# A graph network on one core: the last 1375 nodes of the two averaging layers gathered instead of counted, and nodes counted in groups of five

## The chip, the core and the metric

The kernel runs on one core of a Trainium2 chip. The time is that of one execution on the device, in microseconds (us). The engines are TensorE (PE, with PEld for its weight loads), VectorE (DVE), ScalarE (ACT), GpSimd (POOL) and SyncE (SP, which only issues transfers). Each has its own instruction stream, and they meet through semaphores. The inputs here are fixed, so the graph is the same in every run.

## The reference

The graph has 6250 nodes of 128 features and 106250 edges, sorted by destination (each node also has an edge to itself). Cut to what is computed:

```python
h = relu(layernorm(x))
msg = edge_weight[:, None] * (h[dst] @ W_i + h[src] @ W_j + edge_attr @ W_e)
x = x + segment_sum(msg, dst) + h @ W_self          # layer 0

h = relu(layernorm(x))                              # layers 1 and 2
for W_l, b_l, W_r in ((W1_l, b1_l, W1_r), (W2_l, b2_l, W2_r)):
    mean = segment_sum(h[src], dst) / max(segment_sum(1, dst), 1)
    h = mean @ W_l.T + b_l + h @ W_r.T              # relu between the two
return x + log_softmax(h)
```

## The kernel before

**Layer 0: the chunk loop.** The edges are cut into 64 chunks of 1664 (13 tiles of 128). For each chunk POOL gathers the rows h[src] from a table in DRAM by 13 indirect transfers (line 449), SP loads the edges' attributes, destinations and weights (line 314), and DVE builds 13 one-hot matrices that hold the edge weight in the column of the destination (line 958). PE then multiplies rows, attributes and a matrix of ones by these one-hots in f32 (`sum_window`, line 689: 26 matmuls for rows and attributes, 13 for the ones, each of which the hardware runs as two, so 52 and 26 in the profile). The ones give the sum of the weights of each node. DVE marks the window done (line 973, which lets POOL start the gathers of the chunk after the next) and adds the three sums into accumulators (line 974). The chunks' buffers are double.

**Counting in the same loop.** Layers 1 and 2 use the unweighted graph, and their sums are done as dense products with a matrix of edge counts, which is made once, in the chunk loop. 100 nodes belong to a chunk, in 10 groups of 10. For each group 256 edge records (source block, source place in the block, destination) are loaded by small transfers (line 290, four by SP and six by ACT), DVE turns them into one-hots over 500 keys and over 128 residues (lines 1005, 1015, 1019), with one more key column for the degree (line 1025), PE multiplies the two (line 727, 20 matmuls of 128x500), ACT empties the banks (line 545) and writes the counts to DRAM (line 549).

**Between.** The weight sums are multiplied into h (line 1034), the three sums are mixed by the weights (line 619), and the rows are normalised again and turned (line 605).

**Layers 1 and 2: the two dense passes.** In each pass 14 blocks of 450 nodes ("supers") are worked. Of each, the counts (5625 KB) are loaded into one of two rings, and PE runs 98 matmuls of 128x450 in f16 (line 761: 49 source blocks, each as a high and a low half), and one matmul for the degrees (line 758), from which DVE makes the reciprocal (lines 1071, 1073). DVE scales the sums (line 1076). Between supers PE mixes the finished parts. POOL has no work in the passes.

**Order.** Every engine's stream is written out by hand, in one block for each engine, and pace is set by semaphores: `rows_used` gates the gathers, `hot_ready` the window, `ghot_ready` and `staged_n` the counting, `ring_in` and `super_read` the supers. A test of the data (`fast_row`) chooses between the dense passes and a general path; with these inputs the dense passes run.

Of the kernel before, what the change touches and what calls it, by code (L numbers as in the profile page):

```python
# [5 lines left out]
P = 128  # L6
NODES, EDGES, FEATS = 6250, 106250, 128
BLOCKS = -(-NODES // P)
# [18 lines left out]
GEDGES = GTILES * P  # L27
HALVES = 2 * CHUNKS
SUPER = 9
SNODES = SUPER * HNODES  # L30
SUPERS = 2 * STEPS

SEGMENTS = ((0, 2), (2, 4), (4, 6), (6, 7))

POINTS = CHUNKS * GROUPS // P
# [4 lines left out]
SLOTS = 12  # L40
LATE = STEPS - 2
DEG_AT = 3 * UNROLL + 1
SCALE_1 = 2048.0
assert STEPS * UNROLL == BLOCKS and CHUNKS % 2 == 0 and CHUNKS * GROUPS * GROUP >= NODES
assert GCOLS <= 512 and SUPERS * SUPER <= HALVES and SUPERS * SNODES >= NODES and SCALE_1 * P ** 0.5 < 65504
assert 2 * SNODES >= UNROLL * P and SUPERS * SNODES <= ACC
# [4 lines left out]
def gnn_program(nc, x, src, dst, dst_lines, edges, weights, biases, out):  # L51
# [7 lines left out]
    src_v = src.rearrange("(c p j) -> c p j", p=P, j=TILES)  # L59
    dst_v = dst.rearrange("(c p j) -> c p j", p=P, j=TILES)  # L60
# [6 lines left out]
    table_v = [t.rearrange("(t p) f -> p t f", p=P) for t in table]  # L67

    record = scratch("record", ((PADDED + GEDGES) * RECORD,))
# [5 lines left out]
    with ctx:  # L75
# [10 lines left out]
        GW = GCOLS + P  # L86
        h_all = sb("h_all", [P, max(BLOCKS * FEATS, GROUPS * GTILES * GW // 2)])
        h_sb = h_all[:, 0:BLOCKS * FEATS].rearrange("p (t f) -> p t f", f=FEATS)

        halves = h_all[:, 0:BLOCKS * FEATS].bitcast(f16).rearrange("p (t h f) -> p t h f", t=BLOCKS, h=2)  # L90
# [5 lines left out]
        REGION = max(GATHERED + 2 * STAGED, ACCS + RING)  # L96
# [6 lines left out]
        rows = [region[:, ACCS + b * ROWS:ACCS + (b + 1) * ROWS].rearrange("p (j f) -> p j f", j=TILES) for b in range(2)]  # L103
        edges_at = ACCS + 2 * ROWS
# [9 lines left out]
        assert RING + 2 * SNODES <= 2 * ACC  # L114
        ring = [region[:, at:at + RING].bitcast(f16) for at in (ACCS, ACC)]
        inv_deg = [region[:, ACC + RING + r * SNODES:ACC + RING + (r + 1) * SNODES] for r in range(2)]

        rest_sb = region[:, ACC + RING:ACC + RING + UNROLL * FEATS].rearrange("p (t f) -> p t f", f=FEATS)

# [7 lines left out]
        in_hT, in_accN, in_hots = [0], [0], [0]  # L127
# [6 lines left out]
        iota_i = carve(accN, in_accN, 512, i32)  # L134
# [10 lines left out]
        group_size = region[0:1, GATHERED:GATHERED + CHUNKS * GROUPS]  # L145
        below_row = region[0:1, GATHERED + STAGED:GATHERED + STAGED + CHUNKS * GROUPS + 1]

        HOTS = 2 * GTILES * HALF + 1
        GHOTS = 2 * HOTS
        ghot_all = h_all[:, :].bitcast(f16)  # L150

        def ghot(k, h):
            at = (k * GTILES + h) * GW
            return ghot_all[:, at:at + GCOLS], ghot_all[:, at + GCOLS:at + GW]

        def half_hots(half):
            at = half * HALF * GTILES * GW
            return ghot_all[:, at:at + HALF * GTILES * GW].rearrange("p (n w) -> p n w", w=GW)
# [3 lines left out]
        grec = [sb(f"grec{b}", [P, GROUPS, GTILES, RECORD]) for b in range(2)]  # L162
        gkey = [sb(f"gkey{b}", [P, GROUPS, GTILES, 2]) for b in range(2)]
        w_sb = sb("w_sb", [P, 8, FEATS])
        bias_sb = sb("bias_sb", [P, 2, FEATS])
        iota_h = sb("iota_h", [P, 512], f16)
        ident = sb("ident", [P, P])
        ones = sb("ones", [P, P])
        ones_h = sb("ones_h", [P, P], f16)
        eps_col = sb("eps_col", [P, 1])  # L170
        part_col = sb("part_col", [P, 1])
        pad_rec = sb("pad_rec", [P, RECORD * GTILES])
# [1047 lines left out]
```

## Time and profile before

| | |
|---|---|
| median of the runs | 2389.76 us (2385.45 to 2389.94, 3 runs) |
| the profiled execution's own time, and its span | 2386.59 us, 2384.8 us |
| prologue up to the first window | 0 to 113 us |
| chunk loop, first mark to last | 123.58 to 1709.95 us |
| sums mixed and rows normalised | 1710 to 1758.6 us |
| first dense pass | 1758.6 to 2066 us |
| second dense pass | 2072.8 to 2371 us |
| matmuls of lines 689, 727, 761 | 822.5, 317.3, 544.6 us busy |
| gathers (line 449) | 793.4 us busy on POOL |

The profile is of one execution. Busy time is what an engine spent in instructions; a window's row also gives the clock that was granted to TensorE, as a share of 2.4 GHz. "Idle before, issue" is idle time in which an engine waited for nothing that the profile shows. In section 2 of the page the span is cut into 40 slices of 59.6 us, so slices 3 to 29 are the chunk loop and the last 11 the passes.

### The profile page before, as it was taken

What the parts mean: (1) busy time and instruction counts of PE and PEld (TensorE: products, weight loads), DVE (VectorE), ACT (ScalarE), POOL (GpSimd) and SP (SyncE); (2) the same over time, 40 slices, a digit from 0 to 9 for tenths busy, and PEclk for the clock granted to TensorE, in tenths of its full rate; (3) what the DMA queues carried; (4) which work ended last, traced back from release to release, by engine and by line L of the source; (5) the groups of instructions that cost most, each with busy time, mean ns of one, the idle gap of its engine ahead of it and who ended that gap; (6) DMA issues with size and microseconds to landing.
All of it is one profiled execution on the core that took longest, in us unless ns stands there. A gap on an engine that the chain in (4) does not pass through costs nothing.

```text
span 2384.8 us, 33014 instructions
## 1 busy us (share of the span) xinstructions
PE 1756.0 (74%) x10008; PEld 1245.3 (52%) x10009; DVE 1262.1 (53%) x4380; ACT 431.3 (18%) x916; POOL 823.3 (35%) x923
## 2 busy tenths in 40 slices
PE   1476676676676776765766766766899999899997
PEld 0355555554554554554555555555665455445544
DVE  6366566566565565566565565665762232423323
ACT  4121121121121121121121221211240000101102
POOL 4345455455455455455454454454200000000000
PEclk9688777788777777788777887777899999999999
DMA  6144344344343344343343343443457567576674
GB/s 197 25 124 131 104 131 121 104 133 121 104 143 110 102 137 118 102 145 110 113 135 108 119 132 105 126 125 105 143 206 300 222 275 299 199 278 240 256 293 149
DMA packets 209440, 369.08 MB, mean 155 GB/s; under 512 B 118769, under 2 KB 138737, under 8 KB 209264
## 3 DMA queue, kind: packets, MB, share of 16 engines
q1 hardware_dynamic: 109040, 230.74, 27.1%
q10 hardware_dynamic: 73728, 83.13, 9.9%
q0 software_dynamic: 26624, 54.58, 9.7%
q8 instruction: 28, 0.46, 0.1%
q14 instruction: 20, 0.16, 0.0%
HBM read 278.72 MB, written 89.62 MB: 154 GB/s over the span
## 4 chain that ended last, share of the span: by engine, by line
PE 45%; issue 26%; DVE 24%; ACT 2%; DVEq 1%; DMA 1%; another core or an unknown queue 1%; SPq 0%; ACTq 0%
PE psAE L761 23%; PE psAE L689 14%; DVE h_all L1015 10%; DVE h_all L1019 5%; DVE region L958 5%; PE psW L619 3%; PE psW L727 3%; DVE h_all L1025 1%; ACT region L545 1%; DMA hT<-src 1%; PE psNS L727 1%; PE psNS L605 1%; DVE gkey L1005 1%; PE psAE L727 1%
## 5 line engine op out<-in xcount | busy, mean ns | idle before, releaser
L689 PE MATMUL psAE<-region 128*128 128x128 f32 x3328 | 548.4, 310 | 494.9 <-issue 483.1
L449 POOL DMA_INDIRECT region<-h_table,src_i x832 | 793.4, 954 | 253.6 <-issue 249.3
L689 PEld LDWEIGHTS psAE<-region 128*128 128x128 f32 x3328 | 484.6, 219 | 567.0 <-issue 567.0
L761 PE MATMUL psAE<-region,h_all 128*128 128x450 f16 x2744 | 544.6, 357 | 4.3 <-DVE h_all L1040 3.6
L1015 DVE TENSOR_SCALAR h_all<-iota_h,gkey 128x500 f16<-128x500 f16 x1280 | 412.0, 383 | 106.2 <-issue 97.7
L761 PEld LDWEIGHTS psAE<-region,h_all 128*128 128x128 f16 x2744 | 262.4, 96 | 279.2 <-issue 6.1
L1019 DVE TENSOR_SCALAR h_all<-iota_h,grec 128x128 f16<-128x128 f16 x1280 | 251.8, 268 | 196.3 <-issue 196.1
L545 ACT ACTIVATE region<-psW 128x500 f16<-128x500 f32 x352 | 183.3, 597 | 689.3 <-PE psW L727 668.8
L689 PEld LDWEIGHTS psAE<-region,ones 128*128 128x128 f32 x1664 | 274.9, 261 | 0.0
L689 PE MATMUL psAE<-region,ones 128*128 128x128 f32 x1664 | 274.1, 341 | 0.0
L958 DVE TENSOR_SCALAR region<-iota_h,dst_rel,region 128x128 f32<-128x128 f16 x832 | 220.8, 364 | 9.4 <-issue 9.3
L447 POOL TENSOR_TENSOR pool_turn<-eps_col 128x1 f32<-128x1 f32 x64 | 12.3, 193 | 578.8 <-DVE mark L973 578.7
L727 PE MATMUL psW<-h_all 128*128 128x500 f16 x704 | 164.4, 374 | 29.8 <-ACT region L545 29.8
L545 ACT ACTIVATE region<-psAE 128x500 f16<-128x500 f32 x96 | 58.0, 604 | 594.8 <-PE psNS L727 594.8
L973 DVE MEMSET mark<- 1x2 f32 x64 | 3.8, 60 | 299.7 <-PE psAE L689 299.7
L727 PEld LDWEIGHTS psW<-h_all 128*128 128x128 f16 x704 | 65.6, 97 | 111.4 <-ACT region L545 45.2
L1071 DVE TENSOR_SCALAR region<-psW 128x450 f32<-128x450 f32 x28 | 17.5, 626 | 178.9 <-PE psW L758 178.9
L545 ACT ACTIVATE region<-psNS 128x500 f16<-128x500 f32 x192 | 103.2, 599 | 18.5 <-issue 14.1
L727 PE MATMUL psNS<-h_all 128*128 128x500 f16 x384 | 96.4, 373 | 0.0
L1073 DVE RECIPROCAL region<-region 128x450 f32<-128x450 f32 x28 | 83.1, 2966 | 1.0
L1025 DVE TENSOR_TENSOR h_all<-iota_h,gkey 128x100 f16<-128x100 f16 x128 | 77.7, 607 | 0.0
L619 PE MATMUL psW<-w_sb,region 128*128 128x128 f32 x490 | 72.2, 282 | 2.7 <-ACT region L545 2.7
(163 smaller groups left out, 740.9 us busy)
## 6 DMA issues: line engine op xcount, KB each, us to landing
region<-counts SPq DMA_DIRECT2D x28, 5625.0 KB, 16.3
counts<-region ACTq DMA_DIRECT2D x128, 625.0 KB
region<-edges SPq DMA_DIRECT2D x64, 845.0 KB
region<-h_table,src_i POOLq DMA_INDIRECT x832
grec<-record ACTq DMA_DIRECT2D x384, 3.0 KB
grec<-record SPq DMA_DIRECT2D x256, 3.0 KB
x_sb<-x SPq DMA_DIRECT2D x7, 448.0 KB, 6.7
h_table<-h_all SPq DMA_DIRECT2D x7, 448.0 KB, 5.5
```

Source lines behind the costliest of these rows:

```text
L449: pool.indirect_dma_start(out=rows[b][:, j, :], out_offset=None, in_=table[p][:, :], in_offset=bass.IndirectOffsetOnAxis(ap=src_i[b][:, j: ...
L545: nc.scalar.activation(staged[h][:, :, at:at + GROUP], psC[(b + m) % 2][k - lo][:, 0:GCOLS].rearrange("p (d a) -> p a d", a=KEYS), ACT.Cop ...
L605: last = nc.tensor.transpose(turn_bank[q][:, n * P:(n + 1) * P], (h_sb if p == 0 else z_sb)[:, first + n, :], ident[:, :])
L619: last = nc.tensor.matmul(bank[:, n * FEATS:(n + 1) * FEATS], frm[:, columns], w_sb[:, w, :], start=(k == 0), stop=(k == len(terms) - 1))
L689: last = nc.tensor.matmul(psA[:, n * P:(n + 1) * P], lhs(j), onehot[:, j, :], start=(j == 0), stop=(j == TILES - 1))
L727: done = nc.tensor.matmul(banks[k - lo][:, 0:GCOLS], residues, keys, start=(h == 0), stop=(h == GTILES - 1))
L761: last = nc.tensor.matmul((psA, psE)[r][:, 0:SNODES].rearrange("p (c d) -> p c d", c=SUPER), halves[:, a, n, :], tiles[:, :, a, :], start= ...
L958: last = nc.vector.tensor_scalar(onehot[:, j, :], iota_h[:, 0:P], dst_rel[b][:, j:j + 1], factor[b][:, j:j + 1] if p == 0 else None, ALU.i ...
L1015: nc.vector.tensor_scalar(ghot(k, h)[0], iota_h[:, 0:GCOLS], gkey[b][:, k, h, 0:1], None, ALU.is_equal).then_inc(ghot_ready, 1)
L1019: nc.vector.tensor_scalar(ghot(k, h)[1], iota_h[:, 0:P], grec[b][:, k, h, 2:3], None, ALU.is_equal).then_inc(ghot_ready, 1)
L1025: nc.vector.tensor_tensor(half_hots(half)[:, :, BLOCKS:GCOLS:KEYS], iota_h[:, 0:GCOLS:KEYS].unsqueeze(1).to_broadcast(shape), own.unsqueez ...
L1073: nc.vector.reciprocal(inv_deg[r], inv_deg[r]).then_inc(deg_v[p], 1)
```

## The change

- **Groups of five.** A group is 5 nodes and must hold at most 128 edges, so one tile of records is enough where there were two. A chunk has 20 groups, two to a PSUM bank (`BCOLS` 490 columns); the key matrices are 245 wide. There are still 20 counting matmuls in a chunk, and 20 record loads instead of 10, of four words each (the edge weight is new in it).
- **Degrees and weight sums.** The matmuls against the ones (and the added key column) are gone. Instead each chunk has two small products of one row by 100 nodes (lines 819 and 820), which ACT keeps and writes to a row in DRAM (line 657). After the loop the row of weight sums is broadcast back to all partitions (`accN`), and the reciprocal degrees are made once for all nodes and loaded for each super.
- **Counting stops at chunk 50.** The last 14 chunks have sums and node sums only. The supers are 350 nodes (4390 KB), 14 in a pass, for the first 4875 nodes.
- **The last 1375 nodes** are 11 units of 125. For each unit POOL gathers 18 tiles of 128 rows (512 bytes, the high and low halves of the features) from a table that is written at the start of the pass, DVE builds 18 one-hots, PE runs 18 matmuls of 128x256 and one turn. Two buffers of nine tiles hold one unit. Units 0 to 9 stand behind the supers in `UNIT_AT`, unit 10 at the end.
- The prologue finds 1280 group boundaries instead of 640 (`POINTS` 10), and the memset of `accN` (line 913) is gone. The general path runs when the tests fail (a group over 128 edges, a unit over 2304).

```diff
-GROUP = 10
-KEYS = BLOCKS + 1
+KEYS = BLOCKS
+GROUP = 5
 GCOLS = GROUP * KEYS
-GROUPS = 10
+GROUPS = 20
+BANKS = GROUPS // 2
+BCOLS = 2 * GCOLS
-GTILES = 2
+COUNTED = 50
-SUPER = 9
+SUPER = 7
+UNIT = 125
+UNITS = 11
+UTILES = 18
+UNIT_AT = {2: 0, 3: 1, 4: 2, 6: 3, 7: 4, 8: 5, 9: 6, 11: 7, 12: 8, 13: 9}
-RECORD = 3
-SP_GROUPS = 4
+RECORD = 4
+SP_GROUPS = 8
...
 # SP, behind the chunk loop
+                for b in range(2):
+                    sp.wait_ge(node_out[b], 16 * (CHUNKS // 2))
+                sp.dma_start(accN, node_rows[0:1, :].to_broadcast([P, ACC])).then_inc(node_in, 16)
...
 # POOL, behind the chunk loop
             with pool.If(fast):
-                pass
+                pool.wait_ge(unit_in, 16 * (2 * UNITS + 1))
+                for p in PASSES:
+                    pool.wait_ge(half_out[p], 16 * STEPS)
+                    for u in range(UNITS):
+                        for b in range(2):
+                            if u:
+                                pool.wait_ge(unit_used[p], 2 * (u - 1) + b + 1)
+                            for j in range(UHALF):
+                                pool.indirect_dma_start(
+                                    out=unit_rows[b][:, j, :, :].rearrange("p h f -> p (h f)"), out_offset=None, in_=half_table[p][:, :],
+                                    in_offset=bass.IndirectOffsetOnAxis(ap=unit_src[:, u, b * UHALF + j:b * UHALF + j + 1], axis=0),
+                                ).then_inc(unit_rows_in[p][b], 16)
...
 # ACT, in the chunk loop
+            def keep_nodes(i, b, first, made):
+                act.wait_ge(*made)
+                if not first:
+                    act.wait_ge(node_out[b], i * 16)
+                nc.scalar.activation(node_sb[b], ps_nodes, ACT.Copy).then_inc(node_kept, 1)
+                act.wait_ge(node_kept, i * 2 + (b + 1))
+                act.dma_start(node_rows[:, bass.ds((i * 2 + b) * NCHUNK, NCHUNK)].rearrange("(a r) n -> a r n", a=1),
+                              node_sb[b].rearrange("a (r n) -> a r n", r=2)).then_inc(node_out[b], 16)
...
 # PE, a window
-                sums = [(0, lambda j: rows[b][:, j, :])] + [(1, lambda j: attr[b][:, j, :])] * (p == 0) + [(2, lambda j: ones[:, :])] * (p < 2)
...
 # PE, the counting
-                                    for h in range(GTILES):
-                                        keys, residues = ghot(k, h)
-                                        done = nc.tensor.matmul(banks[k - lo][:, 0:GCOLS], residues, keys, start=(h == 0), stop=(h == GTILES - 1))
+                            for h in range(2):
+                                keys, residues = ghot(2 * k + h)
+                                done = nc.tensor.matmul(banks[k - lo][:, h * GCOLS:(h + 1) * GCOLS], residues, keys, start=True, stop=True)
...
 # PE, in a pass
+            def sum_unit(p, u):
+                for b in range(2):
+                    pe.wait_ge(unit_rows_in[p][b], (u + 1) * (16 * UHALF))
+                    if b == 0:
+                        pe.wait_ge(unit_hot_ready[p], u + 1)
+                    for j in range(UHALF):
+                        last = nc.tensor.matmul(ps_unit[:, 0:2 * FEATS], unit_hot[:, b * UHALF + j, :],
+                                                unit_rows[b][:, j, :, :].rearrange("p h f -> p (h f)"),
+                                                start=(b == 0 and j == 0), stop=(b == 1 and j == UHALF - 1))
+                    last.then_inc(unit_used[p], 1)
...
+                for p in PASSES:
+                    for k in range(SUPERS):
+                        sum_super(p, k)
+                        if k - 1 in UNIT_AT:
+                            turn_unit(p, UNIT_AT[k - 1])
+                        if k in UNIT_AT:
+                            sum_unit(p, UNIT_AT[k])
...
-            nc.vector.memset(accN, 0.0).then_inc(acc_zero[0], 1)
```

TensorE in the body of the chunk loop, before: one window and its counting (`psAE` holds the sums, `region` the rows, attributes and one-hots, `h_all` the counting one-hots).

```order
L689 MATMUL psAE<-region 128x128 x26
L689 MATMUL psAE<-region,ones 128x128 x13
L721 ISA
L724 ISA
L727 MATMUL psW<-h_all 128x500 x8
L727 MATMUL psAE<-h_all 128x500 x2
L724 REGISTER_ALU
L727 MATMUL psNS<-h_all 128x500 x4
L721 REGISTER_ALU
L727 MATMUL psW<-h_all 128x500 x6
```

The same place after the change.

```order
L810 MATMUL psAE<-region 128x128 x13
L841 ISA
L848 ISA
L851 MATMUL psW<-h_all 128x245 x8
L851 MATMUL psAE<-h_all 128x245 x2
L848 REGISTER_ALU
L851 MATMUL psNS<-h_all 128x245 x4
L841 REGISTER_ALU
L815 ISA
L819 MATMUL psW<-h_all,ones 1x100
L820 MATMUL psW<-h_all,ones_h 1x100
L851 MATMUL psW<-h_all 128x245 x6
```

The first row is the second half of the window's 26 matmuls (attributes, then rows). The 13 against the ones are gone, and two small ones stand among the counting.

TensorE in a dense pass, before (two supers, the first of a loop's body).

```order
L761 MATMUL psAE<-region,h_all 128x450 x44
L758 MATMUL psW<-region,ones_h 128x450
L761 MATMUL psAE<-region,h_all 128x450 x54
```

The same after: supers 1 and 2, unit 0, super 3, the turn of unit 0, unit 1.

```order
L884 MATMUL psAE<-region,h_all 128x350 x196
L895 MATMUL psW<-region 128x256 x18
L884 MATMUL psAE<-region,h_all 128x350 x98
L905 MATMUL psW<-ident,region 128x128
L895 MATMUL psW<-region 128x256 x18
```

Each unit's matmuls now stand between those of two supers, so PE comes to them only when the super ahead is done, and goes on only when the unit's rows are there.

GpSimd behind the chunk loop, before.

```order
L458 TENSOR_LOAD fast_row
L458 ISA x2
L459 COMPARE_AND_BRANCH
L459 UNCONDITIONAL_BRANCH
```

The same after.

```order
L566 TENSOR_LOAD fast_row
L566 ISA x2
L567 COMPARE_AND_BRANCH
L576 DMA region<-half_table,region 128x256 x396
L567 UNCONDITIONAL_BRANCH
```

The 396 gathers of both passes (2 times 11 units times 18) are new on an engine that had nothing there.

## Rows read from the trace of the kernel before

**Rows 1.** The page: busy time by engine, granted clock in 40 slices.
```profile
PE 1756.0 (74%) x10008; PEld 1245.3 (52%) x10009; DVE 1262.1 (53%) x4380; ACT 431.3 (18%) x916; POOL 823.3 (35%) x923
...
PEclk9688777788777777788777887777899999999999
```
**Rows 2.** Windows: start:end, us, PE, PEld, DVE, ACT, POOL, PEclk, DMA share, GB/s.
```profile
1200.00:1500.00 300.00, 201.35 (x1157) 160.49 (x1157) 181.47 (x705) 60.83 (x120) 147.79 (x166) 0.78 0.40 119
1800.00:1900.00 100.00, 98.17 (x523) 52.45 (x521) 27.21 (x23) 2.31 (x4) 0.00 (x0) 0.98 0.69 275
```
**Rows 3.** Groups of instructions by line: count | busy us, mean ns | idle before.
```profile
L449 POOL DMA_INDIRECT region<-h_table,src_i x832 | 793.4, 954 | 253.6 <-issue 249.3
L689 PE MATMUL psAE<-region 128*128 128x128 f32 x3328 | 548.4, 310 | 494.9 <-issue 483.1 <-DVE region L958 11.5
L761 PE MATMUL psAE<-region,h_all 128*128 128x450 f16 x2744 | 544.6, 357 | 4.3 <-DVE h_all L1040 3.6 <-issue 0.7
L913 DVE MEMSET region<- 128x6400 f32 x1 | 5.4, 5392 | 1.3 <-issue 1.3
```
**Rows 4.** Timeline of one chunk: start, us, engine, what, [idle before].
```profile
911.08 0.96 POOL L449 DMA_INDIRECT region<-h_table,src_i  x1 [0.47 <-issue]
...
914.95 4.48 PE L689 MATMUL psAE<-region 128*128 128x128 f32 x38 [0.40 <-issue]
...
921.71 0.37 PE L689 MATMUL psAE<-region 128*128 128x128 f32 x1 [1.13 <-issue]
...
926.22 0.94 POOL L449 DMA_INDIRECT region<-h_table,src_i  x1 [0.30 <-issue]
...
929.43 2.06 PE L689 MATMUL psAE<-region 128*128 128x128 f32 x8 [0.34 <-issue]
...
931.29 5.03 PE L689 MATMUL psAE<-region,ones 128*128 128x128 f32 x26
...
936.38 0.06 DVE L973 MEMSET mark<- 1x2 f32 x1 [5.38 <-PE psAE L689]
```
**Rows 5.** Timeline, the first mark and the last.
```profile
123.58 0.06 DVE L973 MEMSET mark<- 1x2 f32 x1 [0.86 <-PE psAE L689]
...
1709.95 0.06 DVE L973 MEMSET mark<- 1x2 f32 x1
```
**Rows 6.** Windows from a burst's first gather: prologue, two chunks; then inside the slow stretch.
```profile
51.13:64.30 13.17, 8.21 (x41) 6.12 (x41) 5.68 (x13) 4.23 (x8) 10.43 (x10) 0.61 0.27 79
124.06:133.22 9.16, 8.30 (x58) 5.95 (x56) 8.90 (x37) 5.02 (x10) 7.03 (x8) 1.00 0.83 265
911.08:919.60 8.52, 7.92 (x54) 5.54 (x53) 8.24 (x33) 5.13 (x10) 6.67 (x7) 1.00 0.85 275
919.60:929.40 9.80, 2.13 (x6) 1.52 (x6) 4.99 (x20) 0.00 (x0) 5.76 (x6) 0.61 0.31 71
...
1335.60:1341.34 5.74, 5.74 (x38) 5.38 (x39) 1.79 (x10) 0.00 (x0) 0.19 (x1) 0.78 0.00 0
1341.34:1350.54 9.20, 8.09 (x55) 5.61 (x53) 9.06 (x38) 5.02 (x10) 7.07 (x8) 1.00 0.79 253
1800.00:1812.00 12.00, 12.00 (x63) 5.83 (x61) 3.59 (x2) 0.00 (x0) 0.00 (x0) 1.00 1.02 420
```
**Rows 7.** Timeline, the prologue's burst of 26 gathers and the record loads behind it.
```profile
51.13 1.15 POOL L449 DMA_INDIRECT region<-h_table,src_i  x1 [0.55 <-issue]
...
71.94 10.51 SPq L290 DMA_DIRECT2D grec<-record  x4
...
86.78 0.60 ACT L522 ACTIVATE hT<-psNS 128x512 f32 x1 [9.30 <-remote]
...
90.24 7.44 ACTq L290 DMA_DIRECT2D grec<-record  x12
```
**Rows 8.** The chain that ended last: one super.
```profile
1767.53 19.20 PE psAE L761 x98
```
**Rows 9.** DMA issues of the page: count, KB each, us to landing.
```profile
region<-counts SPq DMA_DIRECT2D x28, 5625.0 KB, 16.3
```

More of the change, by code:

```diff
@@ new lines, in _ @@
+                sp.dma_start(accN, node_rows[0:1, :].to_broadcast([P, ACC])).then_inc(node_in, 16)
+                for h in range(2):
+                    sp.wait_ge(counts_out[h], 16 * COUNTED)
+                sp.dma_start(deg_lines, node_rows[1, :].rearrange("(p n) -> p n", p=P)).then_inc(deg_in, 16)
+                _, firsts = nc.values_load_multi_w_load_instructions(
+                    unit_first[0:1, :], engines=[sp.engine], min_val=0, max_val=EDGES,
+                    skip_runtime_bounds_check_because="the row was clamped to these bounds when it was written")
@@ new lines, in _, with products @@
+            TERMS = {0: ((accA, W_J), (accE, W_E), (accN, W_I)),
+                     1: ((hT, W1_R), (accA, W1_L)), 2: ((hT, W2_R), (accA, W2_L))}
+            def products(s, q, terms, bank):
+                at, width = PARTS[q]
+                for n in range(width):
+                    columns = slice((s * UNROLL + at + n) * P, (s * UNROLL + at + n + 1) * P)
+                    for k, (frm, w) in enumerate(terms):
+                        last = nc.tensor.matmul(bank[:, n * FEATS:(n + 1) * FEATS], frm[:, columns], w_sb[:, w, :],
+                                                start=(k == 0), stop=(k == len(terms) - 1))
+                return last
@@ new lines, in sum_super @@
+            def sum_super(p, k):
+                r = k % 2
+                pe.wait_ge(ring_in[p][r], (k // 2 + 1) * 16)
+                pe.wait_ge(super_read[p], k + 1)
+                tiles = ring[r].rearrange("p (c a d) -> p c a d", c=SUPER, a=KEYS)
+                for a in range(BLOCKS):
+                    if a % UNROLL == 0 and k == 0:
+                        pe.wait_ge(halves_lo[p], a // UNROLL + 1)
+                    for n in range(2):
+                        last = nc.tensor.matmul((psA, psE)[r][:, 0:SNODES].rearrange("p (c d) -> p c d", c=SUPER), halves[:, a, n, :], tiles[:, :, a, :],
+                                                start=(a == 0 and n == 0), stop=(a == BLOCKS - 1 and n == 1))
+                last.then_inc(super_done[p], 1)
@@ new lines, in _, with load_window @@
+            next_more, next_base = dve.alloc_register("next_more"), dve.alloc_register("next_base")
+            def load_window(c):
+                _, (more, base) = nc.values_load_multi_w_load_instructions(
+                    win_row[0:1, bass.ds(c, 1), :].rearrange("a c n -> a (c n)"), engines=[dve.engine], min_val=0, max_val=NODES - 1,
+                    skip_runtime_bounds_check_because="both were clamped to these bounds when the row was written")
+                dve.reg_mov(next_more, more)
+                dve.reg_mov(next_base, base)
@@ L1001, in count_groups @@
                 c = i * 2 + b
[L1002 to L1007 removed]
+                group_keys(i, b, c)
```

1089 lines of the change are left out of this document (647 added, 442 removed).

## The prediction

> **What bounds it now.** I read the page's busy times first [rows 1]: PE leads with 74% of the span, POOL has 35%. Its clock line splits the span: 7 and 8 tenths through the chunk loop, 9 in the passes. Two windows show why one average won't do [rows 2]. In a pass PE is busy 98.17 of 100 us and DVE 27, so PE's matmul count sets the time. In the loop PE is busy 201 of 300 us, DVE 181, POOL 148: no engine is full. The groups name where the rest is [rows 3]: the window's row matmuls (line 689) have 483 us of idle time ahead of them that is "issue", waiting for nothing the profile shows, and the gathers have a steady gap (0.954 us each, one every 1.25).
>
> The timeline of one chunk shows the pattern [rows 4]. The burst of 13 gathers starts at 911.08, its last at 926.22. The window starts 3.87 us into it and runs 38 matmuls in 4.48 us. From about 920 single matmuls stand alone, with over 1 us before each; at 929.43, 3.2 us after the last gather began, PE runs freely again, but slowly: 26 matmuls take 5.03 us where 38 took 4.48. The windows give the clock behind this [rows 6]: 1.00 up to 919.60, 0.61 through the slow stretch, in which PE gets 6 matmuls and DVE 20 instructions into 9.80 us. Matmuls that run at 1.2 GHz follow a stretch in which PE hardly worked. So a chunk's period is: burst and slow stretch to +18.35, then the rest of the window at low clock, then the mark at 936.38. The mean period is (1709.95 − 123.58)/63 = 25.18 us [rows 5]. POOL's own floor would be 13 × 1.25 + 0.9 = 17.2.
>
> When does the slow stretch begin? Counts of instructions from a burst's first gather answer better than time [rows 6]: 169 in 9.16 us, 157 in 8.52, 166 in 9.20, but 113 in 13.17 us in the prologue, where engines were less busy (sums over the five engines of a row). A line through 169 at 9.16 and 113 at 13.17 is N = 297 − 14 t: every us of gathering takes 14 instructions off what can pass before the slow stretch. It isn't the chunk loop's own doing: in the prologue's burst of 26, transfers for four groups took SP 10.51 us, and ACT waited 9.30 us for something remote [rows 7]; without gathers 12 such loads took 7.44.
>
> The Trainium skill bears on this in "NOTIFIC — the notification-queue block", section "Overflow: three behaviours, one of which stalls the engine": the block that delivers one record for each traced event holds its producers back when its internal queues fill. That would explain a stretch set by a count of instructions and common to all engines; no row shows the queue itself.
>
> **The loop.** Per chunk the change removes the 26 matmuls against ones. They stand last in the window, behind the slow stretch, at low clock: 5.03 us here [rows 4]; in the neighbouring chunks about 4, mean 4.5. Counting keeps 20 matmuls, shorter, beside DVE's building of one-hots, so it gains nothing; ACT's and SP's ten more record loads (7.44/12 = 0.62 us each, [rows 7]) and DVE's node one-hots stand beside the window. 62 periods × −4.5 = −279; the period becomes 20.7. In the last 14 chunks the counting is gone, but it was beside other work: nothing more. Bounds: the floor of POOL gives −8.0 a period (−495), no gain 0. The first and last chunk have no gathers beside them and give −3 and −4 = −7. In the prologue the memset of 5.39 us [rows 3] goes, and five more boundary products come, of which I take 1.4 us as exposed: −4, within 5 either way.
>
> **Between loop and passes.** The weight sums now come back by one broadcast load of 3200 KB. No row shows a broadcast; 5625 KB land in 16.3 us [rows 9], so 3200 KB take 9.3. With the last node row's way to DRAM ahead of it and ACT's last bank evictions gone, +10 (bounds 5 and 20).
>
> **The passes.** A super took 19.20 us for 98 matmuls of 450 columns [rows 8], 0.196 each. With 350 columns 0.152: 28 × 98 × −0.044 = −119. 28 degree matmuls at 0.2 = −6. The units add 396 matmuls of 256 columns, 0.196 × 256/450 = 0.1115 each, +44, and 22 turns and handshakes of about 0.7, +15. Sum −66. The reciprocals of DVE were beside PE: 0. The ring loads shrink and stay hidden behind a super of 14.9 us: 4390 KB at [rows 9]'s rate is 12.7 us.
>
> Then the gathers. A unit's 18 start together when the unit before is read, the last 21.25 us later (17 × 1.25), and by [rows 4] the slow stretch ends 3.3 us after that, at 24.6. When does it begin? A pass issues (63 + 61 + 2)/12 = 10.5 instructions a us [rows 6]; with the unit's one-hots and the gathers, 12.8. 12.8 t = 297 − 14 t gives 11.1 us (bounds: 8.5, as in the loop by time, and 13, as in the prologue). Inside 13.5 us of slow stretch PE gets about 10 matmuls at 1.4 us, worth 1.5; behind it 5.7 us run at low clock, 2.8 lost. So 14.8 a burst. PE reaches 10 units in each pass between supers: 20 × 14.8 = +296. The eleventh burst runs beside the last mixing and is mostly waited for, +16 a pass: +32. Passes together: −66 + 296 + 32 = +262.
>
> **Sum.** 2386.6 (the profiled execution's own time, 1.8 above its span and 3 below the runs' median) − 279 − 7 − 4 + 10 + 262 = 2369. I say **2370**. On the terms' bounds: each us of onset in the passes is worth 22, so −42 to +57; the loop's term leans to less gain (below). This case's own range is 2310 to 2450.
>
> **Rival 1: the bursts cost PE nothing in the passes.** For it: the passes differ from the loop, with no small transfers by ACT and SP and few semaphores. Against it: all 63 bursts of the loop and the one of the prologue have the slow stretch. Then a unit cycle is POOL's 18 × 1.25 = 22.5 us against PE's 14.9 + 2.0; seven neighbouring pairs of supers wait for POOL, 5.6 each, of which I let the mixing between supers fill half, and unit 10 costs 14 more: −66 + 2 × (20 + 14) = +2. Time 2386.6 − 290 + 10 + 2 = **2109**; with all waits filled 2070. The Trainium skill says it this way in "SBUF — State Buffer", section "Who interferes with whom": PE and ACT never wait on anyone. [Rows 4] disagree, with over 1 us before single matmuls that wait for nothing; by that rule alone the time would be that of this rival.
>
> **Rival 2, slower: the loop gives less than 26 matmuls.** Today some 7 us lie between the end of a slow stretch and the next burst. The shortest gap I read is 5.7: PE ran without a pause from 1335.60 to the burst at 1341.34, and that burst still had its 166 instructions [rows 6]. With a period of 20.7 only 2.4 us are left. If what fills up must drain first, the next slow stretch begins earlier and leaves more of the window behind it, at low clock. With a drain that just suffices in 5.7 us, I solve for a period where window rest and gap agree: 52 matmuls, 0.118 each ahead of the stretch, 1.5 in it, 0.2 behind it. It settles at about 22.8, so the gain is 2.4 × 62 = 149 and the time 2370 + 130 = 2500. That is the worst of it, since the drain may be quicker; half way is **2440**. It tips to slower when a period's gain falls under 4.2 us (2370 lies 20 below the median, and 20/62 = 0.3), that is with a period above 21.0, the passes being as in my sum.
>
> **Rival 3: the general path.** A group over 128 edges or a unit over 2304 would send both layers through gathers of all edges, 832 × 1.25 us = 1040 in each of three passes: over 4500. The mean group has 85 edges and the mean unit 2125 (17 an average node), so it is remote.
>
> **Chances.** Forecast (bursts slow the passes, loop gains its 26 matmuls) 0.39, of which 0.24 faster, 0.05 the same, 0.10 slower. Rival 1 0.25, all faster. Rival 2 0.35: 0.03 faster (late onset in the passes), 0.02 same, 0.30 slower. Rival 3 0.01. Faster 0.52, within 0.2% (some 5 us, what a measurement can tell here) 0.07, slower 0.41. The range reaches to rival 1 on one side and to rival 2 on the other: 2060 to 2510, with about 1 in 10 beyond each end.
>
> **What will show it.** Marks of the loop every 20.7 us (rival 2: 22 to 23; POOL's floor: 17.2), with the slow stretch still ending 3.3 us behind a burst's last gather, and beginning after about 160 instructions. Ahead of the first mark no memset. In a pass: supers of 14.9 us where no burst runs, and ones of about 30 where a burst does, with single matmuls of line 884 under "issue" and a clock of 0.5 to 0.6 behind them; for rival 1, instead, PE's idle time before line 895 released by the gathers, and unbroken supers. The forecast fails at once if supers are whole beside gathers, or if a burst of 18 isn't 22.5 us long.

## The result and the profile after

The changed kernel takes 2420.0 us (median of 8 runs) where the kernel before takes 2385.15 (10 runs): the ratio is 1.0146, with a 95% interval of 1.0131 to 1.0162. It is slower, by 1.5%. The forecast was 2370 and faster. One of the eight executions took 2787.2 us and is left out of the ratio; the other seven lie from 2416.6 to 2428.4.

The page of the changed kernel (busy times; granted clock in 40 slices of 60.5 us; groups: count | busy us, mean ns | idle before, releaser), against [rows 1, 3]:

```profile
span 2420.5 us, 31881 instructions
...
PE 1463.6 (60%) x8671; PEld 1107.8 (46%) x8672; DVE 983.8 (41%) x4253; ACT 381.8 (16%) x849; POOL 1207.2 (50%) x1320
...
PEclk9777777777777777767766666987788778878786
...
L810 PE MATMUL psAE<-region 128*128 128x128 f32 x3328 | 593.3, 336 | 467.9 <-issue 462.2
...
L576 POOL DMA_INDIRECT region<-half_table,region x396 | 374.8, 947 | 528.1 <-PE psW L895 301.4
L884 PE MATMUL psAE<-region,h_all 128*128 128x350 f16 x2744 | 514.6, 340 | 190.5 <-issue 186.2
```

PE has 292 us less to do than before (1463.6 for 1756.0), and the kernel is slower all the same. The matmuls of the passes now have 186 us of idle time ahead of them that waits for nothing the profile shows, where line 761 had 0.7 [rows 3], and the granted clock in the slices of the passes has fallen from 9 tenths to 6 to 9.

| stretch, us | before | after | measured | forecast |
|---|---|---|---|---|
| start to first mark | 123.6 | 119.0 | −4.6 | −7 |
| first mark to last (63 periods) | 1586.4 | 1384.7 | −201.7 | −283 |
| last mark to first dense matmul | 48.6 | 47.6 | −1.0 | +10 |
| passes and output | 626.2 | 869.2 | +243.0 | +262 |
| sum (spans) | 2384.8 | 2420.5 | +35.7 | −18 |

The marks and first matmuls behind the table's third column:

```profile
L1228 DVE MEMSET mark<- x64: 60/60/60, 119.0 to 1503.7; 1x2 f32 x64
...
L884 PE MATMUL psAE<-region,h_all x2744: 310/312/500, 1551.3 to 2365.4; 128*128 128x350 f16 x196
```

A pass looks as forecast. In this timeline (start, us, engine, what, [idle before]) unit 0 of the second pass is read at 2043.55, and the gathers of unit 1 start at 2045.00:

```profile
2043.55 2.20 PE L895 MATMUL psW<-region 128*128 128x256 f16 x18
...
2045.58 12.25 PE L884 MATMUL psAE<-region,h_all 128*128 128x350 f16 x80
...
2064.78 0.74 PE L884 MATMUL psAE<-region,h_all 128*128 128x350 f16 x2 [2.22 <-issue]
...
2070.41 1.93 PE L884 MATMUL psAE<-region,h_all 128*128 128x350 f16 x6 [0.26 <-issue]
...
2072.44 0.58 DVE L1293 SCALAR_TENSOR_TENSOR region<-psAE,unscale,region 128x350 f32<-128x350 f32 x1 [22.71 <-PE psAE L884]
```

80 of the super's 98 matmuls pass in 12.25 us, at 0.153 each as worked out. Then come 12.6 us in which 12 more trickle, and the last six take 1.93 behind them, 0.32 each. In the loop the place to look at is the same as in [rows 4]:

```profile
908.45 0.96 POOL L555 DMA_INDIRECT region<-h_table,src_i  x1 [0.47 <-issue]
...
912.78 3.52 PE L810 MATMUL psAE<-region 128*128 128x128 f32 x30
...
921.90 0.37 PE L810 MATMUL psAE<-region 128*128 128x128 f32 x1 [2.53 <-issue]
...
923.16 7.55 ACTq L335 DMA_DIRECT2D grec<-record  x12
...
926.80 3.52 PE L810 MATMUL psAE<-region 128*128 128x128 f32 x17 [1.02 <-issue]
...
930.38 0.06 DVE L1228 MEMSET mark<- 1x2 f32 x1 [2.22 <-PE psAE L810]
...
931.28 2.00 ACT L684 ACTIVATE region<-psW 128x490 f16<-128x490 f32 x4 [11.36 <-issue]
```

30 matmuls pass ahead of the slow stretch where it was 38, and 17 are left behind it, at 0.207 each, where the forecast had 8. That is 1.9 us a period: 22.6 instead of 20.7. The first suspects are to be seen too: twelve record loads of ACT, and evictions that come late behind them.

### The profile page after: what moved, and what is told of

It reads as the page before. It is cut to its first block, busy times and chain, and to the rows that moved or that the text cites. A ratio compares the mean times of both kernels' runs of the same rounds, so it can differ in the third digit from the quotient of the medians.

```text
span 2420.5 us, 31881 instructions
## 1 busy us (share of the span) xinstructions
PE 1463.6 (60%) x8671; PEld 1107.8 (46%) x8672; DVE 983.8 (41%) x4253; ACT 381.8 (16%) x849; POOL 1207.2 (50%) x1320
## 4 chain that ended last, share of the span: by engine, by line
PE 37%; issue 33%; ACTq 14%; ACT 7%; DVE 4%; another core or an unknown queue 3%; DMA 2%; SPq 0%; DVEq 0%
PE psAE L884 21%; ACTq L335 8%; PE psAE L810 8%; ACT region L684 6%; ACTq L331 2%; PE psW L758 2%; PE psW L895 2%; ACTq L659 2%; DVE region L1151 1%; ACTq L688 1%; DMA hT<-src 1%; PE psW L851 1%; PE psNS L851 1%; PE psW L802 1%
## 5 line engine op out<-in xcount | busy, mean ns | idle before, releaser
L810 PE MATMUL psAE<-region 128*128 128x128 f32 x3328 | 593.3, 336 | 467.9 <-issue 462.2
L810 PEld LDWEIGHTS psAE<-region 128*128 128x128 f32 x3328 | 547.0, 248 | 508.4 <-issue 506.3
L576 POOL DMA_INDIRECT region<-half_table,region x396 | 374.8, 947 | 528.1 <-PE psW L895 301.4
L884 PE MATMUL psAE<-region,h_all 128*128 128x350 f16 x2744 | 514.6, 340 | 190.5 <-issue 186.2
L1188 DVE TENSOR_SCALAR h_all<-iota_h,h_all 128x245 f16<-128x245 f16 x1000 | 225.6, 302 | 135.4 <-issue 114.0
L1192 DVE TENSOR_SCALAR h_all<-iota_h,grec 128x128 f16<-128x128 f16 x1000 | 189.8, 265 | 141.7 <-issue 141.7
L684 ACT ACTIVATE region<-psW 128x490 f16<-128x490 f32 x275 | 140.8, 584 | 420.2 <-issue 312.8
L851 PE MATMUL psW<-h_all 128*128 128x245 f16 x550 | 86.1, 307 | 49.0 <-ACT h_all L657 45.1
L684 ACT ACTIVATE region<-psNS 128x490 f16<-128x490 f32 x150 | 78.7, 581 | 14.6 <-ACT region L684 12.8
L1300 DVE TENSOR_SCALAR region<-iota_h,region 128x128 f16<-128x128 f16 x396 | 71.6, 292 | 0.1
## 6 DMA issues: line engine op xcount, KB each, us to landing
region<-counts SPq DMA_DIRECT2D x28, 4287.5 KB
```

The costliest lines, as they stand in the source:

```text
L576: pool.indirect_dma_start(out=unit_rows[b][:, j, :, :].rearrange("p h f -> p (h f)"), out_offset=None, in_=half_table[p][:, :], in_offset= ...
L684: nc.scalar.activation(staged[h][:, :, at:at + 2 * GROUP], psC[(b + m) % 2][k - lo][:, 0:BCOLS].rearrange("p (d a) -> p a d", a=KEYS), ACT ...
L810: last = nc.tensor.matmul(psA[:, n * P:(n + 1) * P], lhs(j), onehot[:, j, :], start=(j == 0), stop=(j == TILES - 1))
L851: done = nc.tensor.matmul(banks[k - lo][:, h * GCOLS:(h + 1) * GCOLS], residues, keys, start=True, stop=True)
L884: last = nc.tensor.matmul((psA, psE)[r][:, 0:SNODES].rearrange("p (c d) -> p c d", c=SUPER), halves[:, a, n, :], tiles[:, :, a, :], start= ...
L1188: nc.vector.tensor_scalar(ghot(k)[0], iota_h[:, 0:GCOLS], gkey[b][:, k, 0:1], None, ALU.is_equal).then_inc(ghot_ready, 1)
```

## The experiments

Times are medians; e1, e2, e5 and e9 were executed once. Each has runs of the kernel before beside it on the same chip, and the medians of these go from 2376 to 2402 us, so a difference between parts of two runs can be off by about 1%. A ratio is to the kernel before on the same chip. "Loop" is from the first mark to the last, 63 periods.

**e1: the gathers of the passes taken away.**

```diff
-                    for u in range(UNITS):
+                    for u in range(1):
...
-                    pe.wait_ge(unit_rows_in[p][b], (u + 1) * (16 * UHALF))
+                    pe.wait_ge(unit_rows_in[p][b], 16 * UHALF)
```

> The changed kernel, but in each dense pass GpSimd gathers only the rows of unit 0, and the ten other units use those same rows (so their sums are left out). Every other instruction of the passes stays. Theory A (the gathers themselves put the slow stretches into the passes): the supers become whole again, 15 us each, and the two passes shrink from 869 us to about 2 x 275 + 15 = 565 to 580, total about 2120. Rival B (the longer passes come from the units' matmuls, turns and waits on PE, not from the gathers): total stays above 2380.

Measured 2141.1 us. Passes and output take 579.7 us, against 869.2: the gathers of ten units in each pass cost 289.5 us, 14.5 a burst. In e1's timeline supers are whole, beside units:

```profile
1710.99 14.97 PE L884 MATMUL psAE<-region,h_all 128*128 128x350 f16 x98
...
1725.91 2.19 PE L895 MATMUL psW<-region 128*128 128x256 f16 x18
```

Theory A holds, rival B falls. Two bursts are left in e1, those of unit 0. The one of the second pass starts at 1857.90 and has its slow stretch: PE gets 8 matmuls into 9.8 us from 1873.5, and the next 95 take 16.95 us, some 11 us lost. The one of the first pass has none:

```profile
1574.72 0.94 POOL L576 DMA_INDIRECT region<-half_table,region  x1 [81.58 <-DMA half_table<-h_all]
...
1586.71 25.53 PE L884 MATMUL psAE<-region,h_all 128*128 128x350 f16 x153 [9.79 <-issue]
...
1595.94 0.94 POOL L576 DMA_INDIRECT region<-half_table,region  x1 [0.30 <-issue]
```

Its 18 gathers go from 1574.72 to 1595.94 like the others, but PE stands idle for 9.8 us inside them and then passes 153 matmuls without a break. So a burst alone doesn't make the stretch; what differs in this one is how little the engines issued beside it. The idle time here is no slow stretch: the counts of the second super, which SP issues at 1570.93 behind the writes of the half table, land at 1586.63, and PE goes on at 1586.71. The changed kernel has the same wait (9.64 us ahead of its matmul at 1578.23), and the kernel before has none like it.

**e2: the ones' matmuls alone taken away; e5: the same with 20 record loads.** e2's edit, and what e5 adds:

```diff
-... + [(2, lambda j: ones[:, :])] * (p < 2)
+... + [(2, lambda j: ones[:, :])] * (p == 1)
...
+                for q in range(2):
+                    engine.dma_start(grec[b][q * 64:q * 64 + 64, k, :, :]..., record[...]...)
```

In both, DVE adds two sums where it added three.

> The kernel before without the 26 matmuls against the ones in each window (the weight sums are left out). It isolates the loop's term. If the 26 matmuls were the whole of the change in the loop, as forecast, the period falls from 25.2 to 20.7 us and the time to about 2106. If a shorter gap between bursts brings the next slow stretch forward, as in the slower rival, the period stays at 22 to 23 and the time is 2190 to 2250. If the changed kernel's 22.6 us come from its doubled record loads and not from the gap, this one shows 20.7 with ten loads a chunk.

> The kernel without the matmuls against ones (e2), with each of its ten record loads of a chunk cut into two of 64 partitions: 20 loads a chunk as in the changed kernel, everything else as in e2 (the weight sums are left out as there). e2 had a period of 21.1 us, the changed kernel 22.6. Theory A (the doubled loads keep ACT and SP issuing through the slow stretch, so that ACT empties the counting banks late and the window starts late): the period rises to 22.3 to 22.8, total 2200 to 2235. Rival B (the rise comes from the node products and their evictions, or from the shorter gap): the period stays within 0.3 of 21.1, total 2115 to 2150.

e2 took 2129.6 us, its loop 1332.0 (21.1 a period); e5 took 2250.4, its loop 1453.9 (23.1). First e2's, then e5's window:

```profile
840.86 0.06 DVE L973 MEMSET mark<- 1x2 f32 x1 [2.12 <-PE psAE L689]
...
847.41 4.48 PE L689 MATMUL psAE<-region 128*128 128x128 f32 x38
...
859.66 2.32 PE L689 MATMUL psAE<-region 128*128 128x128 f32 x10 [1.74 <-issue]
...
862.04 0.06 DVE L973 MEMSET mark<- 1x2 f32 x1 [1.28 <-PE psAE L689]
```

```profile
702.77 0.06 DVE L974 MEMSET mark<- 1x2 f32 x1 [1.79 <-PE psAE L690]
...
708.22 3.81 PE L690 MATMUL psAE<-region 128*128 128x128 f32 x32 [0.40 <-issue]
...
722.78 3.56 PE L690 MATMUL psAE<-region 128*128 128x128 f32 x15 [0.35 <-issue]
...
726.40 0.06 DVE L974 MEMSET mark<- 1x2 f32 x1 [0.89 <-PE psAE L690]
```

e2 still has 38 matmuls ahead of the stretch and 10 behind it, with some 3 us between a stretch's end (18.3 us behind its burst's start) and the next burst. So a short gap does not bring the stretch forward: the slower rival's mechanism falls. With 20 loads it is 32 and 15, near the 30 and 17 of the changed kernel. These chunks are typical: in the middle of the loop e2 mostly has 36 to 39 matmuls ahead of the stretch and 8 or 9 behind it, e5 31 to 33 and 15 to 17, the changed kernel 31 or 32 and 14 to 17. So ten more loads cost 1.9 us a period here. That is above theory A's range, and its way to it (banks emptied late, a late window) is what e13 puts to the test. No run takes the extra loads out of the changed kernel itself.

**e13: six of ACT's loads moved to SP in the changed kernel.** The edit is `SP_GROUPS` 8 to 14.

> The changed kernel with 14 record loads of a chunk on SP and 6 on ACT, where it has 8 and 12 (SP_GROUPS 14). The number of loads stays 20. Theory A (ACT's loads hold up its evictions, those hold up the counting, and the window starts late): ACT is free again before the next chunk, the period falls from 22.6 to 21.2 to 21.8 in the 50 counted chunks, total 2350 to 2390. Rival B (SP now takes over 20 us for its loads in the slow stretch, the records arrive late and DVE waits for them): period 22.6 or more, total 2420 to 2520.

Measured 2415.7 us, ratio to the kernel before 1.013 (1.010 to 1.016): no different from the changed kernel. ACT's wait did go, as this group of ACT from 400 to 1100 us shows, the changed kernel's first, then e13's:

```profile
L684 ACT ACTIVATE region<-psW 128x490 f16<-128x490 f32 x169 | 86.6, 584 | 249.4 <-issue 217.5 <-remote 17.7 <-PE psW L851 14.2
```

```profile
L684 ACT ACTIVATE region<-psW 128x490 f16<-128x490 f32 x169 | 86.7, 588 | 221.2 <-PE psW L851 188.5 <-issue 29.7 <-ACT region L684 3.0
```

217 us of idle time under "issue" ahead of this group became 30, and the loop went only from 1384.7 to 1375.7 us. So ACT's lateness is a sign and not the cause; the loads seem to cost the same whichever engine issues them. Theory A of e13 falls, and its rival (late records) isn't what is seen either: DVE doesn't wait for records in this window (0.0 us of idle time ahead of its first work on them, 6.0 in the changed kernel).

**e6: the groups of five and the small products without the units.** All 64 chunks are counted, and 16 supers of 400 nodes make a pass.

> The first part of the change alone: groups of five, the small node products and the rows in DRAM, all 64 chunks counted, both passes fully dense (16 supers of 400 nodes), no gathers in the passes. From the parts measured so far: loop 63 x 22.6 = 1424 (before 1586), between loop and passes as in the changed kernel, passes as before with 1.6% more columns and without the degree matmuls, about 626. Total 2384.8 - 162 - 5 + 4 = 2222, range 2200 to 2245. If instead the gathers in the passes were what slowed the changed kernel only because of its single-unit buffers, this tells nothing; if this one is not under 2300, the 243 us of the passes are not the gathers' alone.

Measured 2231.2 us, ratio 0.9357 (0.9337 to 0.9378). The forecast from parts was 2222. This half of the change is a gain of 6.4%; the other half, of which the gathers in the passes cost 289.5 us, more than ate it.

**e9: plain transfers instead of gathers in the kernel before.**

```diff
-                            pool.indirect_dma_start(
-                                out=rows[b][:, j, :], out_offset=None, in_=table[p][:, :],
-                                in_offset=bass.IndirectOffsetOnAxis(ap=src_i[b][:, j:j + 1], axis=0),
-                            ).then_inc(rows_in[p][b], 16)
+                            pool.dma_start(rows[b][:, j, :], table[p][j * P:(j + 1) * P, :]).then_inc(rows_in[p][b], 16)
```

> The kernel before with each of GpSimd's 832 indirect gathers replaced by a plain transfer from the same table, of the same 128 rows of 512 bytes, from the same queue (so the rows are the wrong ones and the message sums are left out). Same bytes, same semaphore counts, same count of GpSimd instructions. Theory A (the backlog comes from GpSimd making the descriptors of a gather): no slow stretch at all, clock near 1.0, a period set by DVE and PE of 14 to 17 us, total 1690 to 1880. Rival B (it comes from the transfers, their landing or their semaphores): the slow stretch stays and the total is above 2200.

Measured 1656.3 us, under the expected range; the loop is 878.6 us, 13.9 a period. Its page and one chunk:

```profile
PE 1517.0 (92%) x10008; PEld 1054.2 (64%) x10009; DVE 1156.5 (70%) x4380; ACT 430.9 (26%) x916; POOL 472.2 (29%) x923
...
PEclk9889999999999999999999999999999999999998
```

```profile
605.30 6.93 POOL L449 DMA_DIRECT2D region<-h_table  x13
...
609.59 6.04 PE L686 MATMUL psAE<-region 128*128 128x128 f32 x52
...
615.47 3.07 PE L686 MATMUL psAE<-region,ones 128*128 128x128 f32 x26
```

The same bytes, packets (26624 on GpSimd's queue in both), semaphores and count of GpSimd instructions, and no slow stretch: 52 matmuls on end, then the 26 at 0.118. So the stretch comes with the indirect form. What e9 doesn't separate is the form from what goes with it: its rows are consecutive in the table, where a gather's are scattered and their numbers have to be read. With plain transfers the loop is 708 us shorter, of 1586.

**e3, e4, e7, e8: a wait inside the gathers.** The core of the edit: ahead of gather 7, GpSimd waits until the six before have landed. e4 does it in the changed kernel, and in the passes too, ahead of gathers 7 and 13. e7 (on e6) and e8 (on the kernel before) also wait ahead of each chunk's first gather, until the chunk before has landed.

```diff
+                            if j in (6,):
+                                pool.wait_ge(rests[p], ...)
+                                pool.wait_ge(rows_in[p][b], i * (16 * TILES) + 16 * j)
+                                pool.tensor_tensor(pool_rest[:, :], eps_col[:, :], eps_col[:, :], ALU.add).then_inc(rests[p], 1)
                             pool.indirect_dma_start(
```

> The kernel before, with GpSimd waiting inside each burst of the chunk loop, ahead of its seventh gather, until the first six have landed. Theory A (a backlog grows while gathers are issued and drains when they pause; the slow stretch is a full backlog): the six take 7.5 us, which is shorter than the 8.5 to 9.2 us at which the stretch began, so no stretch appears, the clock stays at 1.0, and the period falls from 25.2 us to 17.5 to 20 us: time 2000 to 2100. Rival B (the stretch follows the whole number of gathers, or a pause of a few us doesn't drain it): the burst only gets longer by the wait, the stretch stays, period 26 to 28, time 2440 to 2550.

> The changed kernel with the same wait: ahead of the seventh gather of 13 in the chunk loop, and ahead of the seventh and thirteenth of a unit's 18 in the passes. Theory A: no slow stretches anywhere; the loop runs at GpSimd's pace with the pauses, 18 to 19.5 us a chunk (about 1190 us for 63), the passes at 290 to 320 us each: time 1990 to 2080. Rival B: 2480 or more.

e3 took 2208.8 us, ratio 0.9279 (0.9223 to 0.9335), and e4 2274.0 (2235 to 2284). Both missed theory A's numbers, and both are over 90 us under the kernel before, which refutes rival B. A chunk of e3 in which it works, and its marks:

```profile
1407.75 0.06 DVE L980 MEMSET mark<- 1x2 f32 x1 [13.70 <-PE psAE L696]
...
1412.47 4.48 PE L696 MATMUL psAE<-region 128*128 128x128 f32 x38 [0.35 <-issue]
...
1417.19 1.73 PE L696 MATMUL psAE<-region 128*128 128x128 f32 x14 [0.24 <-issue]
...
1418.75 3.07 PE L696 MATMUL psAE<-region,ones 128*128 128x128 f32 x26
1419.47 0.87 POOL L455 TENSOR_TENSOR pool_rest<-eps_col 128x1 f32<-128x1 f32 x1 [3.45 <-DMA region<-h_table,src_i]
...
1422.35 0.06 DVE L980 MEMSET mark<- 1x2 f32 x1
...
1453.22 0.06 DVE L980 MEMSET mark<- 1x2 f32 x1 [12.79 <-PE psAE L696]
```

The window runs through at 0.118 us a matmul, and the mark comes after 14.6 us. The next one takes 30.9, since its burst follows without a pause and 13 gathers run on end. That gap in the edit is what e7 and e8 close.

> e6 with two pauses in each chunk's gathers: ahead of the first, until the chunk before has landed, and ahead of the seventh, until the first six have. Theory A (a backlog that drains in a pause): hardly any slow stretches, period 19 to 21 us, total 2060 to 2140. Rival B (GpSimd's own chain of 13 gathers and two landings, 16.3 + 2 x 2.5, is now the bound and eats the gain): period 21 to 22, total 2140 to 2200.

> The kernel before with both pauses of e7. In e3 every second burst followed the one before without a gap, 7 + 6 gathers ran on end, and the slow stretch came back there: periods of 15 and 31 us in turn, 22.3 in the mean. Theory A: with the pause ahead of the first gather too, no run of more than seven gathers is left, all periods are alike at 19.5 to 21 us, total 2030 to 2130 . Rival B (pauses of two to three us each cost what the stretches cost): 2180 to 2240, no better than e3.

e7 took 2092.1 us, ratio 0.8775 (0.8757 to 0.8794), and e8 2097.5, ratio 0.8822 (0.8781 to 0.8863): 20.4 and 20.6 us a period. GpSimd's chain with two pauses is now the bound in e7: ahead of its first instruction of a chunk GpSimd waits 144.9 us in all for its own landings and only 18.9 for a mark.

**e10, e11, e12, e14: shorter pauses.** Instead of waiting for the landing, GpSimd runs tiny instructions that wait for one another: five of them (1.3 us) ahead of gathers 1 and 7 in e10 (on e6), e11 (on the kernel before) and e14 (e10 with the loads of e13), three (0.8 us) ahead of gathers 1, 5 and 9 in e12.

```diff
+                            if g == 0 and j in (0, 6):
+                                for q in range(5):
+                                    pool.wait_ge(rests, ...)
+                                    pool.tensor_tensor(pool_rest[:, :], eps_col[:, :], eps_col[:, :], ALU.add).then_inc(rests, 1)
```

> e7 with each pause made of five tiny GpSimd instructions that wait for one another (about 1.3 us, whatever has landed), instead of waiting for the landing (about 2.9 us idle in e7). If a backlog drains within 1.3 us: no slow stretches, period 18.5 to 19.3 us, total 1990 to 2040. If it needs the 2 to 3 us that a stretch goes on behind a burst's last gather: stretches come back, period 21 to 22.5, total 2130 to 2230.

> The kernel before with e10's short pauses (five tiny dependent GpSimd instructions, 1.3 us) ahead of the first and the seventh gather of each chunk. e8, with waits for the landing instead, took 20.6 us a chunk and 2097 us. It has ten record loads a chunk where e10 has 20. Theory A (drain within 1.3 us, and fewer loads help): period 18.9 to 19.8, total 1985 to 2045, the best so far. Rival B (the ones' 26 matmuls run to the next burst, stretches return): period above 20.6, total 2095 or more.

> The kernel before with three still shorter pauses a chunk (three tiny instructions, 0.8 us, ahead of gathers 1, 5 and 9), so that no more than five gathers run on end. GpSimd's floor is 16.3 + 3 x 0.8 = 18.7. If what counts is how long the gathers run on end: no stretches, period 18.8 to 19.5, total 1980 to 2030. If what counts is the length of the pause, 0.8 us doesn't drain and stretches come back: period 21 to 24, total 2120 to 2310.

> e10 with the same move of six loads from ACT to SP. Theory A: with few slow stretches SP's loads cost little and ACT has slack, period 19.2 to 19.8 instead of 20.0, total 2015 to 2055. Rival B: as in e13, DVE waits for records, total 2070 to 2130.

e10 took 2066.7 us, ratio 0.8674 (0.8655 to 0.8692), between the two expectations: 20.0 us a period, with stretches still in some. e11 took 2138.7, ratio 0.8898 (0.8855 to 0.8941), and e12 2270.2, ratio 0.946 (0.944 to 0.948): in both the stretches come back, as their rivals said. e14 took 2068.1, ratio 0.8668 (0.8646 to 0.8689), the same as e10 and outside both of its ranges. From e10, a pause behind which the trickle goes on:

```profile
904.20 1.31 POOL L543 TENSOR_TENSOR pool_rest<-eps_col 128x1 f32<-128x1 f32 x5
...
911.51 0.36 PE L829 MATMUL psW<-h_all 128*128 128x245 f16 x1 [1.04 <-issue]
```

The length of a pause counts, and not only how many gathers run on end: three pauses of 0.8 us break the gathers into runs of at most five and leave 1469.8 us of loop in e12, two of 1.3 us leave 1343.5 in e11, two waits for the landing 1300.6 in e8. Why 1.3 us is better than the landing in e10 against e7 and worse in e11 against e8 isn't settled; e10 has no ones' matmuls. e10 and e14 are the fastest found, 13% under the kernel before.

## Why the prediction was wrong, step by step

**What bounds it now: right.** The slow stretch comes with GpSimd's bursts and holds all engines; e9 shows it by its absence. The page's rows were read rightly but for one count: the burst at 1341.34 [rows 6] has 164 instructions where the text says 166.

**The loop: the step that failed.** "ACT's and SP's ten more record loads ... stand beside the window." They were put at nothing, and they cost: with ten more of them fewer matmuls pass ahead of the slow stretch (32 for 38 in e5 against e2), and every matmul that no longer does is paid behind it at low clock, 0.2 us instead of 0.12. The loop gained 201.7 us where the forecast had 283. The term of the ones was nearly right by itself: 254 us over the loop (e2) for 279. The rest of the change in the loop then gives back 53; e5 shows the loads alone able to cost more than that, 122 over its loop. A smaller miss in the other direction: the last 14 chunks were put at "nothing more", but without counting their period is some 20 us and not 22.6, and the stretch comes later, with 44 matmuls ahead of it and 3 behind it in this one of 20.16:

```profile
1309.02 0.06 DVE L1228 MEMSET mark<- 1x2 f32 x1 [14.67 <-PE psAE L810]
...
1314.51 7.32 PE L810 MATMUL psAE<-region 128*128 128x128 f32 x44
...
1328.32 0.80 PE L810 MATMUL psAE<-region 128*128 128x128 f32 x3 [1.03 <-issue]
...
1329.18 0.06 DVE L1228 MEMSET mark<- 1x2 f32 x1 [14.41 <-PE psAE L810]
```

**Between loop and passes: over by 11.** The broadcast takes long, but it was issued ahead of the last mark and ran beside the last window:

```profile
1497.52 0.36 SPq L418 DMA_DIRECT2D region<-node_rows  x1
...
1503.67 0.06 DVE L1228 MEMSET mark<- 1x2 f32 x1 [8.88 <-PE psAE L810]
...
1508.86 7.10 DVE L1242 TENSOR_TENSOR region<-region,hT 128x896 f32<-128x896 f32 x7 [4.68 <-DMA region<-node_rows]
```

It landed 11.3 us after its issue, near the 9.3 of the estimate, and cost 4.7.

**The passes: right, +243 for +262, in part by luck.** The 20 bursts that e1 takes away cost 289.5 us, 14.5 each, where the sum has 298 for them (18 at 14.8 and +32). Passes and output of e1 are 46.5 shorter than before, where the sum's −66 and its 14.8 for each of the two bursts left would make −36. Two things lie between. One of those bursts cost nothing, and the ring loads, which the sum called hidden, are once not hidden: the wait of 9.8 us for the second super's counts, with some 2 at low clock behind it. Taking out this wait and the 11 us of the other burst leaves a saving of some 69, an estimate from e1's rows, near the 66. (A super's counts are 4287.5 KB by the page, and not 4390.) The slow stretch ends at 25.4 us for 24.6. It began between some 9 and 13 us in nearly all bursts, and 11.1 was forecast. The way to that number was not right. The line of instructions against time, N = 297 − 14 t, was drawn through two of four bursts, and a third, 157 instructions at 8.52 us [rows 6], already lay 21 under it. In the changed kernel it gives 122 at 12.52 us, 191 at 7.58 and 128 at 12.08. The windows of the changed kernel from a burst's first gather to the stretch give 201, 145 and 123:

```profile
908.45:916.03 7.58, 5.62 (x49) 4.96 (x47) 7.14 (x35) 3.82 (x8) 5.75 (x6) 0.94 0.68 217
...
2045.00:2057.52 12.52, 12.52 (x86) 8.06 (x85) 3.91 (x20) 0.00 (x0) 9.47 (x10) 1.00 1.00 381
...
1309.91:1321.99 12.08, 7.82 (x47) 7.45 (x48) 4.42 (x17) 0.33 (x1) 9.32 (x10) 0.62 0.54 124
```

So neither the count nor the time nor that line of both sets it; that its onset came out inside what was measured is luck. The counts don't hold the record loads and the register instructions around each, and e5 shows that the loads weigh. What exactly is counted, and what fills up, stays open. The Trainium skill's rule in "NOTIFIC — the notification-queue block", section "Overflow: three behaviours, one of which stalls the engine", that the block holds its producers back when its internal queues fill, fits a stretch that depends on how much was issued, but no run shows that queue, and e9, with as many instructions of GpSimd, says that the indirect form is needed for it. If it were that queue, the stretch would belong to the recording of events. Every time here is of an execution that was recorded, so no run says whether the stretch is there when nothing is recorded.

**The rivals.** Rival 1 falls: e1 is near what the passes would have been. PE's 186 us of idle time under "issue" in the passes fall to 17 when the gathers go, and 9.8 of these are the wait for the counts. So the rule of the Trainium skill in "SBUF — State Buffer", section "Who interferes with whom", that PE and ACT never wait on anyone, doesn't hold here if it is read as more than a rule on the buffer's ports. Rival 2 had the period nearly right (22.8 for 22.6 in the counted chunks) and the cause wrong: in e2 the gap is shorter still (3.3 us for 4.1), and the stretch isn't earlier. Its time of 2440 to 2500 was over, by what the last 14 chunks and the smaller terms gave. Rival 3 didn't come.

The sign of the answer hung on 20 us between large terms of opposite sign. The chances said so (0.41 for slower), but the point was on the wrong side because one cost was put at nothing on the ground that it lay beside other work.

## What to carry to other kernels

Where GpSimd issues indirect gathers, treat a long burst as work for every engine. In the kernel before the stretch began 8.5 to 9.2 us into a burst [rows 6], at the seventh or eighth gather. Break the burst with pauses that are long enough (here, waits for the landing, 2 to 3 us, made the kernel 12% faster with a few lines), and don't put gathers beside the densest matmuls only because GpSimd is idle there: that cost 14.5 us a burst. "Beside other work" is free only where issue itself is free: inside such a stretch each extra small transfer or matmul is paid on all engines. When two halves of a change have opposite signs, time them apart: half of this one was worth 6.4%.

## What the runs showed of the hardware that was not expected

- An indirect gather of 128 rows of 512 bytes keeps GpSimd for 0.954 us and a plain transfer of as many rows for 0.543, but the larger price is on the others: with gathers 25.2 us a chunk at a granted clock of 0.84 over the whole run, with plain transfers 13.9 at 0.99.
- The slow stretch ends 18.4 us after the start of a burst of 13 and 25.4 after that of 18, that is 3.2 and 4.1 us behind the last gather's start. A gap of some 3 us behind it is enough for the next burst to begin afresh (e2). A burst of 18 in which PE had stood idle for 9.8 us had no stretch at all (e1).
- Pauses of 0.8 us inside a burst do little (2270 us), of 1.3 us more (2139), waits for the landing most (2097), in the kernel before.
- Moving small loads between queues changed nothing that the runs can tell (e13, e14), their number did (e5: 10 more a chunk, 1.9 us).
